# Sharing eight ring rows between chunks: an activation on ScalarE replaced by a DMA issued by SyncE

## The chip, the cores and the metric

The kernel runs on one core of a Trainium2 chip. The metric is the device time of one launch in microseconds, the median of several runs. The engines are TensorE (PE; PEld is its weight load), VectorE (DVE), ScalarE (ACT), GpSimd (POOL) and SyncE (SP), which here only issues DMAs.

## The reference

A window-attention block (`_L0_conv_ref`) is followed by a modulated deformable convolution with batch norm, ReLU and residual (`_L1_conv_ref`). The change touches the second. In short, for x of 8 x 16 x 64 x 64:

```python
om = conv3x3(x, w_off) + b_off                  # 27 channels: off_y, off_x, mask for 9 taps
py = off_y + row + ky                           # where each tap samples
px = off_x + col + kx
sampled = bilinear(x, py, px) * sigmoid(mask)   # zero outside the image
out = einsum('bckhw,ock->bohw', sampled, w) + b
out = relu(batchnorm(out) * gamma + beta) + x
```

## The kernel before

The attention part fills the first 220 us or so and writes its result, padded, to `xp` in SBUF (128 partitions: 8 images of 16 channels).

The deformable part works on pairs of images (4 pairs, index g), each pair in 8 chunks of 8 image rows: 32 chunks, numbered s. A chunk is 4 steps of 2 rows (SPC = 4), a step is numbered n. Bilinear sampling is done with hat functions: a sample's weight on column c is relu(1 - |px - c|), the same for rows.

For each step:

- SP loads the px coordinates of two rows from a DRAM scratch tensor, broadcast over 64 partitions, once for each of the two images (`load_px`, L409 to L414: two DMAs of 64 partitions x 4608 bytes). Four line buffers hold 8 rows, so the load for a step of the next chunk is issued as soon as the same line of this chunk has been used (`load_next`, L427: it waits on `wt_ready`, then issues).
- ACT turns them into horizontal hats: Abs in place (L1168), then Relu into `wt` (L1171), in `hats`. The Relu waits for the taps of two steps before, as `wt` has two buffers.
- PE multiplies hats with image rows that already hold x times the tap's weights (`taps`, `step_taps`, recorded as L1337), in three groups of PSUM banks.
- DVE multiplies each group with the vertical weights (L910), and two steps later sums what POOL has folded (L619, L622) into the output (L921).
- POOL and ACT also make the vertical weights, once a chunk (L581, L589, L1201, L1206).

The image rows stand in `imgf`/`img4`: a row is 144 floats (9 taps x 16 outputs) in each of the 128 partitions, 576 bytes. Two ring halves of 16 rows begin at `RING`; a chunk reads the half s % 2. The second 8 rows of a half are made new for each chunk: PE multiplies 8 rows of x (`xr`, copied from `xp` by SP in `copy_rows`, L399 to L407) by the weights `wgr` in three rounds (`next_rows`, `slot_round`), and ACT evacuates them (`slots_out`, L1187). The first 8 rows are the same as the second 8 of the other half, so they are copied: `share_rows` (L1208), on ACT as the activation L1216, in the third of a chunk's four steps (`chunk_weights`, L1218). For the first chunk of a pair they come from rows kept at `FIRSTS`. The copy's end increments `shared`; PE waits for it at the head of a chunk (`rows_in`, L1669), and ACT waits for it before it overwrites the source with the rows of the next round (`chunk_weights`).

`copy_rows(s + 1)` stands in SP's queue behind the loads of lines 0 and 2 of chunk s and ahead of those of lines 4 and 6. It copies the rows of x (264 KB), and for 8 of the chunks also `wgr` (72 KB), which are the same for all chunks of a pair. PE waits for both, on semaphores of their own, at the head of the next chunk (`next_rows`, L1662).

SP's queue is in order. In the first 16 chunks it also carries, every other chunk, the stores of coordinates of the second half of the images (L361) and small copies of `xp` for the offset convolution (`copy_few`, L391, which increments `xs_in[0]`). In the seven chunks that begin with s = 20 it carries `gather_unit` (L441 to L455): after each chunk's loads, it reads a unit's place from SBUF into registers and issues seven small DMAs, for samples that fall outside the band.

PE's work in a chunk is in program order: wait for the copy, image rows of the next chunk (round 0), step 0, offsets or far work, step 1, round 1, step 2, round 2, step 3. ACT's is: hats of step 0; hats of step 1, evacuation of round 0, Abs of the vertical weights; hats of step 2, the copy, Relu of the vertical weights; hats of step 3, evacuation of rounds 1 and 2.

Of the kernel before, what the change touches and what calls it, by code (L numbers as in the profile page):

```python
# [9 lines left out]
ACT = mybir.ActivationFunctionType  # L10
# [14 lines left out]
NCH = HW // CH  # L25
RPC = CH // W
# [17 lines left out]
STEPS, SPC = H // 2, RPC // 2  # L44
# [8 lines left out]
RING, FIRSTS = TOP, TOP + 4 * RPC  # L53
FEW = (RPC + 2) * (W + 2)
# [73 lines left out]
def build(nc, x, wpack, rpack, boff, consts, selc, out):  # L128
    ctx = ExitStack()
    with ctx:  # L130
# [3 lines left out]
        def sem(name):  # L134
            return ctx.enter_context(nc.semaphore(name))
# [9 lines left out]
        xp = sb("xp", [P, XROWS * (W + 2)])  # L145
# [6 lines left out]
        wg = sb("wg", [P, PAIRS, KK * C])  # L152
# [44 lines left out]
        wgr = cut(2 * KK * C).rearrange("p (u a) -> p u a", u=2)  # L197
# [49 lines left out]
        imgf = img.rearrange("p (r a) -> p r a", a=KK * C)  # L247
# [18 lines left out]
        def done(n, per=1):  # L266
            return (n + 3) * per
# [28 lines left out]
        om_ready, om_out, tr_ready, py_out, mk_out = sem("om_ready"), sem("om_out"), sem("tr_ready"), sem("py_out"), sem("mk_out")  # L296
        slot_ready = sem("slot_ready")
        xs_in = [sem("xs_in%d" % j) for j in range(4)]
        shared, xr_in, wg_in = sem("shared"), [sem("xr_in0"), sem("xr_in1")], [sem("wg_in0"), sem("wg_in1")]
        px_stored = [sem("px_stored0"), sem("px_stored1")]  # L300
        zeros_ready = sem("zeros_ready")

# [71 lines left out]
        def _(sp):  # L374
# [16 lines left out]
            def copy_few(n):  # L391

                if n >= 1:
                    sp.wait_ge(om_ready, done(NCH + n - 1))
                for g, xs in zip((1, 3), xs_few):
                    for kx in range(3):
                        a = (XPAD - 1 + n * RPC) * (W + 2) + kx
                        sp.dma_start(xs[32 * kx:32 * (kx + 1), 0:FEW - kx], xp[32 * g:32 * (g + 1), a:a + FEW - kx]).then_inc(xs_in[0], 16)

            def copy_rows(s):  # L400

                if s >= 2:
                    sp.wait_ge(slot_ready, done(3 * (s - 2) + 2))
                a = ((s + 1) % NCH * RPC + RPC + XPAD - TOP) * (W + 2)
                sp.dma_start(xr[s % 2].rearrange("p r c -> p (r c)"), xp[:, a:a + RPC * (W + 2)]).then_inc(xr_in[s % 2], 16)
                if s < 2 or (s + 1) % NCH < 2:
                    sp.dma_start(wgr[:, s % 2, :], wg[:, (s + 1) // NCH, :]).then_inc(wg_in[s % 2], 16)  # L407

            def load_px(g, y, line, loaded):  # L409

# [5 lines left out]
            for n in range(NCH):  # L416
                sp.wait_ge(om_out, done(n))
                store_px(sp, n, 0)
                if n == 1:
                    sp.wait_ge(px_stored[0], stored_by(0))  # L420
                    for line in range(0, PXR, GR):
                        load_px(0, line, line, px_in)
                if n == 4:
                    copy_few(0)
                    copy_rows(0)

            def load_next(s):  # L427

                g, c = (s + 1) // NCH, (s + 1) % NCH
                if s == 0:  # L430
                    for u in range(2):
                        sp.wait_ge(px_stored[u], stored_by(NCH - 2 + u))
                if s == AHEAD - 1:
                    sp.wait_ge(px_stored[0], stored_by(2 * NCH - 1))
                for line in range(0, RPC, GR):
                    sp.wait_ge(wt_ready, done(s * SPC + line // GR))
                    load_px(g, c * RPC + line, line, px_in)
                    if line == GR:
                        if s + 1 < PAIRS * NCH - 1:
                            copy_rows(s + 1)  # L440

            def gather_unit(s):

# [581 lines left out]
        def _(act):  # L1025
            a = nc.scalar
# [4 lines left out]
            for half in range(2):  # L1031
                act.dma_start(bcol[W * half:W * half + 2 * OC, :], boff[2 * OC * half:2 * OC * (half + 1), :]).then_inc(b_in, 16)
            for s, n in ((k_out, 2), (q_staged, 4), (ln_ready, 2), (q_out, 2), (v_out, 2), (exp_ready, 2), (vt_out, 6), (pt_out, 4),
                         (ye_out, 2), (sg_ready, 2), (row_out, 2), (fi_out, 2), (mk_out, 2), (py_out, 2), (g_im_out, 6), (ab_ready, 2), (wt_ready, 2), (shared, 1), (g_ab, 2), (g_wt, 2), (z_ready, 2)):
                act.sem_inc(s, n)
            act.wait_ge(warm_ready, 1)
            a.activation(small[:, 63:64], small[:, 62:63], ACT.Sqrt)
# [167 lines left out]
                rows = aw4[:, bass.ds(RPC * yc, RPC)].rearrange("p r k j -> p (r k j)")  # L1205
                a.activation(rows, rows, ACT.Relu, bias=1.0, scale=-1.0).then_inc(ready, 1)  # L1206

            def share_rows(s):  # L1208

                src, dst = FIRSTS + RPC * (s // NCH), RING + 2 * RPC * ((s + 1) % 2)  # L1210
                if s % NCH < NCH - 1:
                    src = RING + 2 * RPC * (s % 2) + RPC
                act.wait_ge(row_out, done(3 * s - 1))
                act.wait_ge(fi_out, 3 * 4 + 5)
                act.wait_ge(t_ready, 3 + 3 * SPC * s)
                a.activation(imgf[:, dst:dst + RPC, :], imgf[:, src:src + RPC, :], ACT.Copy).then_inc(shared, 1)  # L1216

            def chunk_weights(g, c, u, last):  # L1218
                s = g * NCH + c
                end = c == NCH - 1  # L1220
                slot = RING + 2 * RPC * ((s + 1) % 2) + RPC
                for i in range(SPC):
                    hats(s * SPC + i, i, s + 1)
                    if i in (1, 3) and not (last and end):
                        b = i // 2
                        act.wait_ge(t_ready, 3 + 3 * SPC * s)
                        act.wait_ge(shared, s + 1)
                        slots_out(3 * s + b, slot + 3 * b, b, slot_bank(s, b))
                    if i == 2 and s < AHEAD and s % 2 == 1:
                        samples_out(NCH + s // 2, 7)  # L1230
                    if i == 2 and not (last and end):
                        share_rows(s)
                    if i == 1 and not (last and end):
                        act.wait_ge(ad_ready, s + 2)
                        act.sem_inc(act_turn, 1)
                        away(0 if end else c + 1, aa_ready)
                    if i == 2 and not (last and end):
                        act.wait_ge(aa_ready, s + 2)
                        act.sem_inc(act_turn, 1)
                        vertical_hat(0 if end else c + 1, ar_ready)  # L1240
                if not (last and end):
                    slots_out(3 * s + 2, slot + 6, 2, slot_bank(s, 2))
# [92 lines left out]
        def _(pe):  # L1335
# [264 lines left out]
            def between_in_loop(n, u):  # L1600

                if u == 0:
                    pe.wait_ge(xs_in[0], 16 * 6 * (n + 2))
                    turn(n)
                    offsets(7, xs_few, 0)
                else:
                    to_samples(n + NCH, 7, 0)
# [54 lines left out]
            def next_rows(s, j, e, b, bank):  # L1662

                if b == 0:
                    pe.wait_ge(xr_in[e], j * 16 + 16)
                    pe.wait_ge(wg_in[e], (j + e >> 2) * 16 + 16)
                slot_round(3 * s + b, e, b, bank)

            def rows_in(s, j, e):  # L1669

                pe.wait_ge(row_out, done(3 * s - 1))
                pe.wait_ge(shared, s + 1)

            def two_chunks(j, offsets_too):

# [111 lines left out]
```

## Time and profile before

| | us |
|---|---|
| median of 3 runs | 768.67 |
| lowest, highest | 764.63, 771.67 |
| the profiled execution | 764.63 |
| its span, first to last instruction | 762.7 |
| busy: PE, DVE, ACT, POOL | 627.5, 593.1, 555.4, 512.3 |
| mean granted clock of TensorE | 0.95 of full speed |

The profile is of one execution. A row of groups reads: line, engine, operation, out<-in by the program's names, shapes, count; then busy us and mean ns of one; then idle time of the engine before them and who ended it. `region` holds most tiles (image rows, hats, weights), `x` what was x0's space, `PS` is PSUM. A DMA has a row where it is issued, and the view of DMAs says how long after that its data had landed. KB are of 1024 bytes, GB/s of 10^9. The DMA share is the mean busy share of the 16 DMA engines; it can come out slightly above 1.

### The profile page before, as it was taken

To read this page: it belongs to the slowest core of one execution; us is meant where nothing else is said; L and a number is where in the kernel's file an instruction comes from. 1 tells how busy PE (TensorE), PEld (TensorE's weight loads), DVE (VectorE), ACT (ScalarE), POOL (GpSimd) and SP (SyncE) were. 2 spreads that over 40 slices of the span, in tenths; PEclk is the share of its full clock that TensorE was granted. 3 is DMA by queue.
4 is the path that set the end of the run, shared out by engine and by line. 5 is a ranking of instruction groups with operands and counts; after the bars stand their busy time and mean duration, and the time that the engine had idled before them with its cause. 6 is when DMAs were issued, how large, how long until landed. Compare 5 with 4: busy or idle time off the path is not lost. (4 is left out here: it accounts for less than half of the span.)

```text
span 762.7 us, 31118 instructions
## 1 busy us (share of the span) xinstructions
PE 627.5 (82%) x12632; PEld 458.7 (60%) x12632; DVE 593.1 (78%) x910; ACT 555.4 (73%) x869; POOL 512.3 (67%) x469
## 2 busy tenths in 40 slices
PE   5998999997699987999899999788777788788632
PEld 1334666665335566777777777666666676678522
DVE  2386877786432277999999999989999989888935
ACT  2565767767213398899999999968979998997615
POOL 4035445542141168899999999969889989887820
PEclk9999999999699999999999999989999999998967
DMA  5000000000067279889889999958768999986202
GB/s 184 1 0 1 2 1 0 0 0 2 0 145 171 62 170 225 194 197 235 211 208 230 212 205 222 211 125 202 191 142 194 218 197 211 207 197 156 58 2 111
DMA packets 47306, 101.11 MB, mean 133 GB/s; under 512 B 22271, under 2 KB 23423, under 8 KB 46976
## 3 DMA queue, kind: packets, MB, share of 16 engines
q1 hardware_dynamic: 45378, 99.55, 55.2%
q8 instruction: 45, 0.74, 0.4%
q10 hardware_dynamic: 1854, 0.58, 0.4%
q14 instruction: 29, 0.24, 0.1%
HBM read 79.47 MB, written 3.28 MB: 108 GB/s over the span
## 5 line engine op out<-in xcount | busy, mean ns | idle before, releaser
L1337 PE MATMUL PS<-region 64*64 64x112 f32 (+4 forms) x11152 | 438.6, 274 | 70.5 <-DVE region L910 23.5
L1337 PEld LDWEIGHTS PS<-region 64*64 64x64 f32 (+2 forms) x11152 | 350.2, 137 | 139.1 <-issue 103.5
L910 DVE TENSOR_TENSOR region<-PS,region 128x672 f32<-128x672 f32 x384 | 307.0, 851 | 36.5 <-PE PS L1337 32.2
L619 POOL TENSOR_TENSOR region<-region 128x960 f32<-128x960 f32 x128 | 240.2, 1876 | 35.9 <-DVE region L910 35.6
L1171 ACT ACTIVATE region<-region 128x1152 f32<-128x1152 f32 x128 | 149.1, 1165 | 22.7 <-PE PS L1337 10.9
L1168 ACT ACTIVATE region<-region,cst 128x1152 f32<-128x1152 f32 x128 | 159.4, 1246 | 2.2 <-DMA region<-px_scratch 2.1
L622 POOL TENSOR_TENSOR region<-region 128x320 f32<-128x320 f32 x128 | 117.9, 921 | 10.0
L921 DVE TENSOR_REDUCE region<-region 128x32 f32<-128x736 f32 x128 | 116.2, 908 | 0.0
L542 POOL TENSOR_TENSOR region<-region,cst 128x512 f32<-128x512 f32 x32 | 33.9, 1058 | 64.2 <-PE PS L1424 59.6
L1187 ACT ACTIVATE region<-PS 128x432 f32<-128x432 f32 (+1 forms) x93 | 44.0, 480 | 23.9 <-PE PS L1337 23.7
L581 POOL TENSOR_TENSOR region<-x,cst 128x504 f32<-128x504 f32 x32 | 34.4, 1075 | 24.0 <-ACT x L1298 12.1
L1095 ACT ACTIVATE region<-PS 128x512 f32<-128x512 f32 x32 | 19.1, 597 | 35.8 <-PE PS L1432 35.8
L589 POOL TENSOR_TENSOR region<-region 128x504 f32<-128x504 f32 x32 | 34.0, 1064 | 11.1 <-ACT region L1206 11.1
L1216 ACT ACTIVATE region<-region 128x1152 f32<-128x1152 f32 x31 | 35.7, 1152 | 0.0
L740 DVE RECIPROCAL region<-PS 128x16 f32<-128x16 f32 x32 | 8.3, 258 | 30.5 <-PE PS L1337 30.5
L767 DVE SCALAR_TENSOR_TENSOR PS<-region,wr,PS 128x504 f32<-128x504 f32 (+3 forms) x40 | 29.0, 725 | 0.0
L1432 PEld LDWEIGHTS PS<-cst,region 128*128 128x128 f32 x160 | 16.9, 140 | 18.9 <-issue 14.2
L1432 PE MATMUL PS<-cst,region 128*128 128x128 f32 x160 | 24.3, 282 | 3.1 <-ACT region L1101 2.1
L1337 PE MATMUL PS<-two,bd 128*128 128x512 f32 x48 | 23.6, 652 | 1.8 <-DVE two L843 1.1
L519 POOL COPY region<-region 128x32 f32<-128x32 f32 x8 | 2.3, 293 | 33.7 <-ACT region L1051 33.7
L1337 PE MATMUL PS<-region,bd 128*128 128x512 f32 x48 | 24.0, 624 | 1.1 <-ACT region L1057 1.0
L871 DVE SCALAR_TENSOR_TENSOR two<-PS,bcol,cst 128x512 f32<-128x512 f32 x16 | 11.9, 746 | 16.4 <-PE PS L1337 16.4
(140 smaller groups left out, 660.4 us busy)
## 6 DMA issues: line engine op xcount, KB each, us to landing
region<-px_scratch SPq DMA_DIRECT2D x256, 288.0 KB, 5.4
region<-xp SPq DMA_DIRECT2D x31, 264.0 KB, 6.4
out<-region SPq DMA_DIRECT2D x4, 512.0 KB, 3.0
x<-xp SPq DMA_DIRECT2D x16, 82.5 KB, 2.3
x<-xp SPq DMA_DIRECT2D x16, 82.4 KB, 2.2
x<-xp SPq DMA_DIRECT2D x16, 82.2 KB, 2.1
cst<-in_consts SPq DMA_DIRECT2D x1, 1102.5 KB, 9.4
x<-in_x SPq DMA_DIRECT2D x1, 1024.0 KB, 11.4
```

The lines of the kernel that those rows point to most:

```text
L581: pool.tensor_tensor(aw4[:, rows], py4[:, rows, bass.ds(g, 1), :].rearrange("p r g k -> p (r g) k").unsqueeze(3).to_broadcast([P, RPC, KK, ...
L589: pool.tensor_tensor(aw4[:, rows], aw4[:, rows], mk4[:, rows, bass.ds(g, 1), :].rearrange("p r g k -> p (r g) k").unsqueeze(3).to_broadcas ...
L619: pool.tensor_tensor(two_rows[:, :, :, 0:NA - FOLD], two_rows[:, :, :, 0:NA - FOLD], two_rows[:, :, :, FOLD:NA], ALU.add).then_inc(half_re ...
L622: pool.tensor_tensor(two_rows[:, :, :, 0:FOLD - KEEP], two_rows[:, :, :, 0:FOLD - KEEP], two_rows[:, :, :, KEEP:FOLD], ALU.add).then_inc(f ...
L910: v.tensor_tensor(uu[:, 2 * u:2 * u + 2, :, lo:hi], PS[:, banks:banks + 2, 0:(hi - lo) * C].rearrange("p h (a o) -> p h o a", o=C), awf[:, ...
L921: v.tensor_reduce(totals(2 * (n % STEPS), n // STEPS), uu[:, b:b + 2, :, 0:KEEP], AX.X, ALU.add).then_inc(os_ready, 1)
L1168: a.activation(rows, rows, ACT.Abs, bias=c_("negx")).then_inc(ab_ready, 1)
L1171: a.activation(wt[:, i % 2].rearrange("p q k s -> p (q k s)"), rows, ACT.Relu, bias=1.0, scale=-1.0).then_inc(wt_ready, 1)
L1187: a.activation(img4[:, :, bass.ds(slot, ROUNDS[b]), :].rearrange("p k r o -> p r k o"), PS[:, bank, 0:KK * C * ROUNDS[b]].rearrange("p (r ...
L1216: a.activation(imgf[:, dst:dst + RPC, :], imgf[:, src:src + RPC, :], ACT.Copy).then_inc(shared, 1)
L1337: return nc.tensor.matmul(o, l, r, start=start, stop=stop)
L1432: ins = nc.tensor.transpose(PS[:, 6, P * t:P * (t + 1)] if t < 4 else PS[:, 7, 0:P], ee[:, u, P * t:P * (t + 1)], ident)
```

## The change

The activation L1216 is removed from ACT. `share_rows` moves to SP's queue, as one DMA from SBUF to SBUF of 128 partitions x 8 rows x 576 bytes, with the same three waits, issued between the loads of line 2 and `copy_rows(s + 1)`. It increments one of two semaphores by the chunk's parity. `wgr` is now copied with every chunk's rows, and rows and weights share one semaphore per buffer. `copy_few` gets a semaphore of its own.

```diff
--- before.py
+++ after.py
@@ -296,7 +296,7 @@
         om_ready, om_out, tr_ready, py_out, mk_out = sem("om_ready"), sem("om_out"), sem("tr_ready"), sem("py_out"), sem("mk_out")
         slot_ready = sem("slot_ready")
         xs_in = [sem("xs_in%d" % j) for j in range(4)]
-        shared, xr_in, wg_in = sem("shared"), [sem("xr_in0"), sem("xr_in1")], [sem("wg_in0"), sem("wg_in1")]
+        few_in, shared_in, xr_in = sem("few_in"), [sem("shared_in0"), sem("shared_in1")], [sem("xr_in0"), sem("xr_in1")]
         px_stored = [sem("px_stored0"), sem("px_stored1")]
         zeros_ready = sem("zeros_ready")
 
@@ -395,7 +395,7 @@
                 for g, xs in zip((1, 3), xs_few):
                     for kx in range(3):
                         a = (XPAD - 1 + n * RPC) * (W + 2) + kx
-                        sp.dma_start(xs[32 * kx:32 * (kx + 1), 0:FEW - kx], xp[32 * g:32 * (g + 1), a:a + FEW - kx]).then_inc(xs_in[0], 16)
+                        sp.dma_start(xs[32 * kx:32 * (kx + 1), 0:FEW - kx], xp[32 * g:32 * (g + 1), a:a + FEW - kx]).then_inc(few_in, 16)
 
             def copy_rows(s):
 
@@ -403,8 +403,7 @@
                     sp.wait_ge(slot_ready, done(3 * (s - 2) + 2))
                 a = ((s + 1) % NCH * RPC + RPC + XPAD - TOP) * (W + 2)
                 sp.dma_start(xr[s % 2].rearrange("p r c -> p (r c)"), xp[:, a:a + RPC * (W + 2)]).then_inc(xr_in[s % 2], 16)
-                if s < 2 or (s + 1) % NCH < 2:
-                    sp.dma_start(wgr[:, s % 2, :], wg[:, (s + 1) // NCH, :]).then_inc(wg_in[s % 2], 16)
+                sp.dma_start(wgr[:, s % 2, :], wg[:, (s + 1) // NCH, :]).then_inc(xr_in[s % 2], 16)
 
             def load_px(g, y, line, loaded):
 
@@ -423,6 +422,7 @@
                 if n == 4:
                     copy_few(0)
                     copy_rows(0)
+            sp.sem_inc(shared_in[1], 16)
 
             def load_next(s):
 
@@ -436,8 +436,20 @@
                     sp.wait_ge(wt_ready, done(s * SPC + line // GR))
                     load_px(g, c * RPC + line, line, px_in)
                     if line == GR:
+                        share_rows(s)
                         if s + 1 < PAIRS * NCH - 1:
                             copy_rows(s + 1)
+
+            def share_rows(s):
+
+                src, dst = FIRSTS + RPC * (s // NCH), RING + 2 * RPC * ((s + 1) % 2)
+                if s % NCH < NCH - 1:
+                    src = RING + 2 * RPC * (s % 2) + RPC
+                if s >= 1:
+                    sp.wait_ge(row_out, done(3 * s - 1))
+                sp.wait_ge(fi_out, 3 * 4 + 5)
+                sp.wait_ge(t_ready, 3 + 3 * SPC * s)
+                sp.dma_start(imgf[:, dst:dst + RPC, :].rearrange("p r a -> p (r a)"), imgf[:, src:src + RPC, :].rearrange("p r a -> p (r a)")).then_inc(shared_in[s % 2], 16)
 
             def gather_unit(s):
 
@@ -1031,7 +1043,7 @@
             for half in range(2):
                 act.dma_start(bcol[W * half:W * half + 2 * OC, :], boff[2 * OC * half:2 * OC * (half + 1), :]).then_inc(b_in, 16)
             for s, n in ((k_out, 2), (q_staged, 4), (ln_ready, 2), (q_out, 2), (v_out, 2), (exp_ready, 2), (vt_out, 6), (pt_out, 4),
-                         (ye_out, 2), (sg_ready, 2), (row_out, 2), (fi_out, 2), (mk_out, 2), (py_out, 2), (g_im_out, 6), (ab_ready, 2), (wt_ready, 2), (shared, 1), (g_ab, 2), (g_wt, 2), (z_ready, 2)):
+                         (ye_out, 2), (sg_ready, 2), (row_out, 2), (fi_out, 2), (mk_out, 2), (py_out, 2), (g_im_out, 6), (ab_ready, 2), (wt_ready, 2), (g_ab, 2), (g_wt, 2), (z_ready, 2)):
                 act.sem_inc(s, n)
             act.wait_ge(warm_ready, 1)
             a.activation(small[:, 63:64], small[:, 62:63], ACT.Sqrt)
@@ -1205,16 +1217,6 @@
                 rows = aw4[:, bass.ds(RPC * yc, RPC)].rearrange("p r k j -> p (r k j)")
                 a.activation(rows, rows, ACT.Relu, bias=1.0, scale=-1.0).then_inc(ready, 1)
 
-            def share_rows(s):
-
-                src, dst = FIRSTS + RPC * (s // NCH), RING + 2 * RPC * ((s + 1) % 2)
-                if s % NCH < NCH - 1:
-                    src = RING + 2 * RPC * (s % 2) + RPC
-                act.wait_ge(row_out, done(3 * s - 1))
-                act.wait_ge(fi_out, 3 * 4 + 5)
-                act.wait_ge(t_ready, 3 + 3 * SPC * s)
-                a.activation(imgf[:, dst:dst + RPC, :], imgf[:, src:src + RPC, :], ACT.Copy).then_inc(shared, 1)
-
             def chunk_weights(g, c, u, last):
                 s = g * NCH + c
                 end = c == NCH - 1
@@ -1224,12 +1226,10 @@
                     if i in (1, 3) and not (last and end):
                         b = i // 2
                         act.wait_ge(t_ready, 3 + 3 * SPC * s)
-                        act.wait_ge(shared, s + 1)
+                        act.wait_ge(shared_in[(s + 1) % 2], 16 * (s // 2 + 1))
                         slots_out(3 * s + b, slot + 3 * b, b, slot_bank(s, b))
                     if i == 2 and s < AHEAD and s % 2 == 1:
                         samples_out(NCH + s // 2, 7)
-                    if i == 2 and not (last and end):
-                        share_rows(s)
                     if i == 1 and not (last and end):
                         act.wait_ge(ad_ready, s + 2)
                         act.sem_inc(act_turn, 1)
@@ -1600,7 +1600,7 @@
             def between_in_loop(n, u):
 
                 if u == 0:
-                    pe.wait_ge(xs_in[0], 16 * 6 * (n + 2))
+                    pe.wait_ge(few_in, 16 * 6 * (n + 1))
                     turn(n)
                     offsets(7, xs_few, 0)
                 else:
@@ -1662,14 +1662,13 @@
             def next_rows(s, j, e, b, bank):
 
                 if b == 0:
-                    pe.wait_ge(xr_in[e], j * 16 + 16)
-                    pe.wait_ge(wg_in[e], (j + e >> 2) * 16 + 16)
+                    pe.wait_ge(xr_in[e], j * 32 + 32)
                 slot_round(3 * s + b, e, b, bank)
 
             def rows_in(s, j, e):
 
                 pe.wait_ge(row_out, done(3 * s - 1))
-                pe.wait_ge(shared, s + 1)
+                pe.wait_ge(shared_in[1 - e], j * 16 + 16)
 
             def two_chunks(j, offsets_too):
```

## Rows read from the trace of the kernel before

**Rows 1.** The page: busy tenths in 40 slices of 19.07 us.

```profile
DVE  2386877786432277999999999989999989888935
ACT  2565767767213398899999999968979998997615
POOL 4035445542141168899999999969889989887820
...
PEclk9999999999699999999999999989999999998967
DMA  5000000000067279889889999958768999986202
```

**Rows 2.** Windows: length, busy us of each engine (instructions), granted clock, DMA share, GB/s.

```profile
core 0: us, PE busy (x) PEld busy (x) DVE busy (x) ACT busy (x) POOL busy (x), PEclk, DMA share, GB/s
256.15:256.85 0.70, 0.70 (x16) 0.69 (x16) 0.00 (x0) 0.47 (x2) 0.00 (x0) 1.00 0.89 285
320.00:480.00 160.00, 147.74 (x3934) 116.58 (x3936) 156.10 (x202) 150.18 (x177) 154.47 (x119) 1.00 0.92 214
496.00:560.00 64.00, 50.97 (x1380) 42.34 (x1381) 59.57 (x77) 52.62 (x59) 54.82 (x42) 0.93 0.75 177
560.00:656.00 96.00, 74.82 (x2170) 65.00 (x2170) 87.01 (x109) 84.00 (x94) 88.82 (x68) 0.96 0.86 189
656.00:724.00 68.00, 54.33 (x1642) 49.44 (x1634) 60.68 (x76) 55.27 (x62) 57.83 (x43) 0.92 0.63 154
```

**Rows 3.** Groups of DVE, 320 to 480 us (columns as in part 5 of the page).

```profile
L910 DVE TENSOR_TENSOR region<-PS,region 128x672 f32<-128x672 f32 x143 | 113.7, 851 | 3.9 <-PE PS L1337 2.4
L921 DVE TENSOR_REDUCE region<-region 128x32 f32<-128x736 f32 x47 | 42.7, 909 | 0.0
```

**Rows 4.** The copy on the page, and copies in the chain that ended last (start, us).

```profile
L1216 ACT ACTIVATE region<-region 128x1152 f32<-128x1152 f32 x31 | 35.7, 1152 | 0.0
...
599.27 1.15 ACT region L1216
...
613.83 1.15 ACT region L1216
...
628.10 1.15 ACT region L1216
...
703.61 1.15 ACT region L1216
```

**Rows 5.** DMA issues, 320 to 480 us: count, KB each, median us to landing.

```profile
region<-px_scratch SPq DMA_DIRECT2D x94, 288.0 KB, 5.5
region<-xp SPq DMA_DIRECT2D x12, 264.0 KB, 6.4
...
region<-wg SPq DMA_DIRECT2D x3, 72.0 KB, 6.1
```

**Rows 6.** Timelines of SP and of ACT, 411 to 419 us (start, us, engine).

```profile
411.03 0.60 SPq L405 DMA_DIRECT2D region<-xp  x1
...
418.18 0.41 ACT L1187 ACTIVATE region<-PS 128x288 f32<-128x288 f32 x1 [0.62 <-PE PS L1337]
```

**Rows 7.** Timeline of SP, 613 to 629 us; waits, 560 to 656 us.

```profile
613.33 2.53 SPq L412 DMA_DIRECT2D region<-px_scratch  x4
615.91 0.59 SPq L405 DMA_DIRECT2D region<-xp  x1
616.55 2.55 SPq L412 DMA_DIRECT2D region<-px_scratch  x4
620.43 1.64 SPq L448 DMA_DIRECT2D x<-px_scratch  x2
...
626.45 2.53 SPq L412 DMA_DIRECT2D region<-px_scratch  x4
...
PE PS L1337 <- DMA region<-xp: 8.1, 4, 3.4
...
PE PS L1337 <- DMA region<-wg: 4.1, 2, 2.8
```

## The prediction

> **What bounds the kernel now.** I read the profiled execution: span 762.7 us, run 764.63 us, which is 4.04 us under the median of the three runs shown (768.67). The forecast is made against that execution and then moved by 4.04 us.
>
> First the slices of the page [rows 1]. From the sixteenth slice to the thirty-sixth, DVE, ACT and POOL stand at 7 to 9 tenths with few exceptions, and the DMA engines mostly at 8 or 9. This is the loop over 32 chunks, from 272 to 724 us. Four resources that are nearly full at once mean that taking work from one gains nothing unless it is the one that sets the pace, and giving work to another can cost.
>
> Then the windows [rows 2]. From 320 to 480 us (first half: two image pairs) DVE is busy 156.10 of 160 us, ACT 150.18, POOL 154.47, and the DMA share is 0.92 at 214 GB/s. From 560 to 656 us (the far units are gathered) DVE is at 87.01 of 96 and the DMA share is 0.86. From 656 to 724 us DVE is at 60.68 of 68, DMA 0.63, and the granted clock 0.92.
>
> The groups of DVE in 320:480 [rows 3] give the period: L910 has 143 products, 12 a chunk, so 11.92 chunks in 160 us, or 13.43 us a chunk. Per chunk DVE does 12 x 0.851 + 4 x 0.909 = 13.85 us by means that overlap a little at their ends; it idles 3.9 us in the whole stretch. DVE sets the pace there, and ACT doesn't: it has 9.8 us idle in 160. The DMA engines are the next: 0.92 x 13.43 = 12.35 us of work a chunk, 1.08 us free.
>
> **The change, part by part.**
>
> 1. *The copy leaves ACT.* 31 copies of 1.15 us, 35.7 us in all [rows 4]. Beside a DVE that is busy 97.6% of the stretch, the 16 in the first half bring at most DVE's 3.9 us of idle time; I take nothing. In the second half ACT is on the chain that ended last, and I count seven copies on it between 586 and 704 us, of which four rows stand [rows 4]; four of the seven lie before 656 us, three behind. I take 1.15 us for each: -4.6 and -3.4 us. What is late next behind a removed copy is the following hat of the same ACT queue (L1206, L1168), then SP's load of coordinates behind it.
>
> 2. *The same bytes go through the DMA engines.* The copy is 128 partitions of 8 rows of 144 floats, 4608 bytes each: twice a load of coordinates, which is 288.0 KB [rows 5], so 576 KB. The weights of the rows, 72.0 KB [rows 5], were sent for 8 chunks and are now sent for all 31. Together 648 KB or 0.664 MB in 23 chunks, 576 KB in the others. No row shows this transfer, so it is bounded by its neighbours. Low end: the first transfer of image rows, also SBUF to SBUF over 128 partitions and alone on the engines, moved 285 GB/s at a share of 0.89 [rows 2], 320 GB/s at full share: 2.07 us. High end: the mixture of the loop, 214 GB/s at 0.92 [rows 2], 233 GB/s at full share: 2.85 us. I take 2.3 us, nearer to the first row, which is the same path. Then DMA work is 12.35 + 2.3 = 14.65 us a chunk against a period of 13.43: 1.22 us over. The bounds give 14.42 and 15.20, so 1.0 and 1.8 us over. The stretch 272:496 holds 16 chunks; the first has a lighter load, so 15 x 1.2 = **+18 us** (15 to 27). There is no cover: the 1.08 us that was free is used in this sum. If the transfers slip wholly beside the others it is 0, which is the other end.
>
> The Trainium skill (SBUF — State Buffer, "Door 1: The DMA port swizzle (why `[64,N]` ≈ `[32,N]`)") says that a transfer to partitions 0..63 reaches 8 of the 16 ports, about 218 GB/s, and one to all 128 reaches 16, 436 GB/s. By that figure the added bytes would move in an estimated 1.5 us, and the copy would partly use ports that the loads of coordinates leave idle. The sum above would then be 13.9 us, or +6 us over 15 chunks. The trace has 320 GB/s for the transfer over 128 partitions.
>
> 3. *SP issues more.* Each chunk has one DMA_DIRECT2D for the copy and mostly one for weights, about 0.60 us apiece like L405 [rows 6]. They stand after the loads of lines 0 and 2, ahead of the image rows and of the loads of lines 4 and 6. The three waits that move to SP (rows evacuated, first images, taps of the chunk before) have been satisfied by then, since SP has just waited for hats that come later on ACT and PE; I take 0 for them. In most chunks SP has room. While the far units are gathered it hasn't: from the load at 613.33 to the same load at 626.45, SP works through 13.12 us with hardly a gap [rows 7], while the period is 14.27 us (the copies at 613.83 and 628.10 [rows 4]). With 1.2 us more its own cycle is 14.3.
>
> 4. *Image rows come later.* They are issued 0.6 us later and drain behind 576 KB, about 2.1 us: 2.7 us. In the first half there was slack: issued at 411.03 [rows 6], landed 6.4 us later by the median [rows 5], at 417.4, and needed after the step whose rows ACT took over at 418.18 [rows 6], plus one step of DVE of 3.3 us (3 x 0.851 + 0.909, overlapping), near 421.4. That is 4.0 us of slack, 1.3 us with the change: enough until the engines queue. In the gathering phase there is none: PE waited 8.1 us for image rows and 4.1 us for their weights, six waits [rows 7]. 2.7 us more comes into the loop every other chunk, since a late start of one chunk also gives the next transfer more time: 7 x 2.7 / 2 = **+9.5 us** (0, if a queue that is late anyway hides it, to 19 if it counts every time).
>
> 5. *The semaphores* (one for the small rows, two for copies, one shared by rows and weights) cost nothing that a row shows: the same waits on landings instead of on ACT. ACT's evacuation and PE's start of a chunk now wait for the landing of the copy; it is issued ahead of the image rows and shares their slack.
>
> Sum: 18 + 9.5 - 4.6 - 3.4 = +19.5 us. 764.63 + 19.5 = 784.1, and with 4.04: **788.2 us**.
>
> **The rivals.**
>
> A, the forecast: the DMA engines become the bound of the first half. For it: they are at 0.92 over 160 us [rows 2], and 18% more bytes can't fit at the rates shown. Against it: the rate may rise with a friendlier mix. 788.2 us, own range 778 to 802.
>
> B, the copy slips in and ACT's relief counts. The landings stay under the slack of 4.0 us, DVE regains 3.9 us [rows 3], and the seven copies on the chain give 8.0 us [rows 4]. 768.67 - 11.9 = 756.8 us. It decides where the added transfer costs under 1.08 us of DMA time a chunk net of what it overlaps. The low-end row, 2.07 us, is twice that. The skill's rule on ports in step 2 leans this way, since loads over 64 partitions leave half of the ports idle.
>
> C, no change: part of the transfer is hidden (0.3 us a chunk left over, +4.5 us), SP's lateness costs half of mine (+4.7), and ACT gives back 8.0. 768.67 + 1.2 = 769.9 us.
>
> D, image rows are late in every chunk, not only while gathering: PE stops at the head of each, as in the six waits of 2.0 us each [rows 7]. Over half of the other 24 chunks, 12 x 2.0 = 24 us comes on top of A, and a PE that stops was granted less clock (0.92 to 0.96 in the stretches with stops, 1.00 without [rows 2]). 812 us.
>
> That the change doesn't do what it says is excluded for the copy itself: it leaves ACT's list. What can remain is its wait: if the landing is later than ACT's turn, ACT stands idle where it copied. That is inside A and D.
>
> **How the numbers follow.** A 0.55, B 0.15, C 0.17, D 0.13. The time is A's, 788.2. The range leaves out a part of B below and of D above: 762 to 811. A measurement of this kernel tells apart about 1%, that is 7.7 us: slower by over 1% (above 776.4) is nearly all of A (0.53) and D, 0.66. Faster by over 1% (below 761.0) is most of B, 0.13. Within 1%: 0.21.
>
> **What would show it.** Right if the DMA share of 320:480 is 0.98 or more, DVE's busy share there falls from 0.976 to about 0.90 with waits on PE, the median landing of coordinates grows from 5.5 us to 7 or more, ACT shows waits for them in the first half where it had none, and the far-unit phase has a period near 15 us with longer waits of PE for image rows. Wrong if the DMA share stays near 0.92 with the same period (B), or if the rate at full share climbs to 260 GB/s and more, so that more bytes take no more time. Wrong in its size if the time is lost at one kind of wait, PE for image rows, with DMA engines that have gaps (D).

## The result, and the profile after

The changed kernel takes 798.64 us (median of 4 runs, 797.23 to 802.63), the kernel before 766.65 us (median of 4, 762.99 to 771.67). The ratio is 1.042, 95% interval 1.035 to 1.050: slower by 32 us. The forecast was 788.2 us, range 762 to 811; it was +19.5 us on a median of 768.67, so the size of the change was put at three fifths of what came. The profiled execution took 798.62 us with a span of 796.7 us, 34.0 us more than the one shown of before.

Lines have moved: L922 is the product (before L910), L933 the sum, L1180 and L1183 the hats, L1199 the evacuation of image rows, L411 the load of coordinates, L452 the new DMA. First the slices of the page after, 19.9 us each:

```profile
DVE  2377877786421476999899998898987888869935
ACT  2656676665214665988778887586867877868514
...
PEclk9999999998899998999999999899998998989956
DMA  4000000000275496999999998978979989988302
```

Against [rows 1], the DMA engines stand at 9 tenths nearly throughout the first half (slices 17 to 24), while DVE and ACT lose some. Then the windows (columns as in [rows 2]):

```profile
320.00:480.00 160.00, 144.20 (x3786) 114.90 (x3780) 151.42 (x195) 134.16 (x162) 150.25 (x115) 0.98 1.02 252
592.00:688.00 96.00, 75.96 (x1991) 67.36 (x1990) 80.56 (x100) 73.04 (x82) 81.58 (x63) 0.88 0.93 220
688.00:760.00 72.00, 50.10 (x1568) 45.59 (x1567) 61.60 (x76) 48.44 (x55) 58.82 (x44) 0.95 0.71 177
```

From 320 to 480 us the share of the DMA engines is 1.02, where it was 0.92 [rows 2]: they are full. Their rate is 252 GB/s, so 247 at full share, where it was 233. DVE is busy 151.42 of 160 us, not 156.10, and ACT 134.16, not 150.18. The relief of ACT is there, and it turns into idle time. While the far units are gathered (592 to 688), the granted clock is 0.88.

Groups of DVE and DMA issues of that window, columns as in [rows 3] and [rows 5]:

```profile
L922 DVE TENSOR_TENSOR region<-PS,region 128x672 f32<-128x672 f32 x138 | 110.0, 850 | 8.6 <-PE PS L1337 7.0
L933 DVE TENSOR_REDUCE region<-region 128x32 f32<-128x736 f32 x46 | 41.8, 908 | 0.0
```

```profile
q1 hardware_dynamic: 15313, 40.34, 102.0%
...
region<-px_scratch SPq DMA_DIRECT2D x92, 288.0 KB, 6.9
region<-region SPq DMA_DIRECT2D x12, 576.0 KB, 7.7
region<-xp SPq DMA_DIRECT2D x12, 264.0 KB, 7.1
region<-wg SPq DMA_DIRECT2D x12, 72.0 KB, 8.3
```

138 products are 11.5 chunks, 13.91 us each, against 13.43 [rows 3]. Work of the DMA engines is 1.02 x 13.91 = 14.19 us a chunk, against 12.35: the change added 1.84 us. Coordinates land 6.9 us behind their issue (5.5 before), the copy after 7.7, the weights, which are last in the queue, after 8.3.

Waits of the whole loop after (who waited for whom: us, times, longest):

```profile
ACT region L1199 <- PE PS L1337: 72.4, 40, 6.9
...
DVE region L922 <- PE PS L1337: 62.6, 57, 5.0
PE PS L1337 <- issue: 45.5, 24, 5.8
...
PE PS L1337 <- DMA region<-wg: 18.9, 10, 3.2
```

DVE waits 62.6 us for PE, and ACT waits 72.4 us for PE's image rows. PE itself waits 18.9 us for the weights, the last transfer of the group that starts a chunk, and 45.5 us for nothing that the profile names. Before, the stops of the second kind were 21.1 us, and PE's waits for image rows and weights 12.2 [rows 7]:

```profile
PE PS L1337 <- issue: 21.1, 23, 3.3
```

So PE is what stops. One stop of the unnamed kind, and three windows around it:

```profile
303.39 2.85 PE L1337 MATMUL PS<-region 64*64 64x112 f32 x46 [5.76 <-issue]
```

```profile
297.00:300.00 3.00, 0.64 (x24) 0.42 (x16) 2.44 (x3) 2.90 (x4) 2.09 (x2) 1.00 0.99 205
300.00:303.00 3.00, 0.00 (x0) 0.00 (x0) 0.00 (x0) 0.95 (x1) 0.68 (x1) 0.86 0.72 182
303.00:306.00 3.00, 2.61 (x46) 2.60 (x48) 1.25 (x2) 0.40 (x1) 0.00 (x0) 0.50 0.22 50
```

PE stands for 5.76 us, and when it starts again the granted clock is 0.50 for 3 us, which is 1.2 GHz instead of 2.4. The 46 matmuls behind it take 2.85 us, 62 ns each, where the 122 that start at 293.76 us took 3.87 us, 32 ns each. A stop costs more than its length.

Where the 34.0 us lie: a chunk has 12 products of DVE, so the starts of every twelfth product give the length of each chunk in both traces. Summed by stage (us):

| chunks | before | after | difference | forecast |
|---|---|---|---|---|
| 0 and 1 | 31.4 | 38.7 | +7.4 | |
| 2 to 15 | 191.5 | 198.5 | +6.9 | +18 with 0 and 1 |
| 16 to 19 | 62.7 | 67.6 | +4.9 | 0 |
| 20 to 26 (far units) | 98.8 | 109.0 | +10.2 | +9.5 - 4.6 |
| 27 to 31 | 71.1 | 73.8 | +2.8 | -3.4 |
| ahead of and behind the loop | | | +1.8 | 0 |

In chunks 2 to 15 the loss isn't even: nine of the fourteen have their old length to within 0.1 us, and five (6, 7, 8, 13 and 14) carry it all. The landings say why. From chunk 3 to chunk 7 the weights land 6.8, 7.5, 8.3, 9.0, then 9.8 and 10.4 us behind their issue: the queue falls a little further behind in each chunk and uses up slack that costs nothing. Then PE stops for it:

```profile
390.68 1.76 PE L1337 MATMUL PS<-region 64*64 64x144 f32 x19 [2.43 <-DMA region<-wg]
```

In chunk 9 they land after 6.4 us again, and the lag grows anew to 11.0 us in chunk 14. So the overload is small in each chunk and is paid in bursts.

### The profile page after: what moved, and what is told of

The parts are those of the page before. It is cut to its first block and busy times, and to the rows that moved or that the text cites. A ratio compares the mean times of both kernels' runs of the same rounds, so it can differ in the third digit from the quotient of the medians.

```text
span 796.7 us, 31101 instructions
## 1 busy us (share of the span) xinstructions
PE 640.0 (80%) x12632; PEld 474.0 (59%) x12632; DVE 594.9 (75%) x910; ACT 523.4 (66%) x838; POOL 511.9 (64%) x469
## 5 line engine op out<-in xcount | busy, mean ns | idle before, releaser
L1337 PE MATMUL PS<-region 64*64 64x112 f32 (+4 forms) x11152 | 448.4, 281 | 90.8 <-issue 43.4
L1337 PEld LDWEIGHTS PS<-region 64*64 64x64 f32 (+2 forms) x11152 | 363.9, 141 | 155.8 <-issue 129.6
L922 DVE TENSOR_TENSOR region<-PS,region 128x672 f32<-128x672 f32 x384 | 308.5, 851 | 67.0 <-PE PS L1337 62.6
L1183 ACT ACTIVATE region<-region 128x1152 f32<-128x1152 f32 x128 | 149.1, 1165 | 38.6 <-PE PS L1337 28.2
L1180 ACT ACTIVATE region<-region,cst 128x1152 f32<-128x1152 f32 x128 | 159.3, 1245 | 0.4 <-DMA region<-px_scratch 0.3
L933 DVE TENSOR_REDUCE region<-region 128x32 f32<-128x736 f32 x128 | 116.1, 907 | 0.0
L1199 ACT ACTIVATE region<-PS 128x432 f32<-128x432 f32 (+1 forms) x93 | 44.7, 481 | 72.4 <-PE PS L1337 72.4
L601 POOL TENSOR_TENSOR region<-region 128x504 f32<-128x504 f32 x32 | 33.9, 1061 | 11.1 <-ACT region L1218 11.1
L1432 PEld LDWEIGHTS PS<-cst,region 128*128 128x128 f32 x160 | 16.9, 140 | 18.5 <-issue 14.2
L883 DVE SCALAR_TENSOR_TENSOR two<-PS,bcol,cst 128x512 f32<-128x512 f32 x16 | 11.9, 746 | 16.4 <-PE PS L1337 16.4
L740 DVE TENSOR_REDUCE region<-PS 128x8 f32<-128x512 f32 x32 | 21.8, 680 | 2.3 <-PE PS L1337 2.3
```

Of the source, the lines that this page charges most:

```text
L601: pool.tensor_tensor(aw4[:, rows], aw4[:, rows], mk4[:, rows, bass.ds(g, 1), :].rearrange("p r g k -> p (r g) k").unsqueeze(3).to_broadcas ...
L922: v.tensor_tensor(uu[:, 2 * u:2 * u + 2, :, lo:hi], PS[:, banks:banks + 2, 0:(hi - lo) * C].rearrange("p h (a o) -> p h o a", o=C), awf[:, ...
L933: v.tensor_reduce(totals(2 * (n % STEPS), n // STEPS), uu[:, b:b + 2, :, 0:KEEP], AX.X, ALU.add).then_inc(os_ready, 1)
L1180: a.activation(rows, rows, ACT.Abs, bias=c_("negx")).then_inc(ab_ready, 1)
L1183: a.activation(wt[:, i % 2].rearrange("p q k s -> p (q k s)"), rows, ACT.Relu, bias=1.0, scale=-1.0).then_inc(wt_ready, 1)
L1199: a.activation(img4[:, :, bass.ds(slot, ROUNDS[b]), :].rearrange("p k r o -> p r k o"), PS[:, bank, 0:KK * C * ROUNDS[b]].rearrange("p (r ...
```

## The experiments

Theories at the start. T, throughput: the bytes on the DMA engines set the time, with a threshold where the free time ends. L, lateness: the last transfer at the head of a chunk comes late, whatever the load. S: SP's extra issues and waits. Later C: PE's own code, which also comes by DMA (the queue "instruction" in the view of DMAs), arrives late behind the copies. Each median stands beside that of the kernel before on the same chip.

**e1: weights only when they change.**

```diff
-                sp.dma_start(wgr[:, s % 2, :], wg[:, (s + 1) // NCH, :]).then_inc(xr_in[s % 2], 16)
+                if s < 2 or (s + 1) % NCH < 2:
+                    sp.dma_start(wgr[:, s % 2, :], wg[:, (s + 1) // NCH, :]).then_inc(xr_in[s % 2], 16)
+                else:
+                    sp.sem_inc(xr_in[s % 2], 16)
```

> The changed kernel, but the weights of the image rows (72 KB) are sent for 8 chunks only, as before. Theory L (lateness: PE stops at the head of a chunk for the last of copy, rows and weights to land, and is granted less clock behind the stop): the last landing comes about 0.9 us earlier (0.6 us of issue, 0.3 us of transfer) at the dozen stops, so 8 to 14 us less than the 798.6 us of the changed kernel. Theory T (throughput: the bytes on the DMA engines set the period): 0.3 us a chunk in the first half, 2 to 5 us less.

Measured 795.78 us, ratio 1.039 (1.034 to 1.045): 2.9 us less than the changed kernel. That is T's size, not L's, but the intervals of the two ratios (1.034 to 1.045, 1.035 to 1.050) overlap, so this run alone doesn't tell them apart. The weights are a small part.

**e2: one ring row of eight by DMA.**

```diff
-                sp.dma_start(imgf[:, dst:dst + RPC, :].rearrange("p r a -> p (r a)"), imgf[:, src:src + RPC, :].rearrange("p r a -> p (r a)")).then_inc(shared_in[s % 2], 16)
+                sp.dma_start(imgf[:, dst:dst + 1, :].rearrange("p r a -> p (r a)"), imgf[:, src:src + 1, :].rearrange("p r a -> p (r a)")).then_inc(shared_in[s % 2], 16)
```

> The changed kernel, but the DMA copies one of the eight ring rows (72 KB instead of 576 KB); the other seven keep old values, which changes the output and no time of any other instruction. L and T both expect most of the loss back, 20 to 30 us under 798.6, since both blame the bytes. A third theory, S (SP's extra issues and the waits placed in its queue), expects the time to stay within 6 us of 798.6.

Measured 768.64 us beside 767.21, ratio 1.001 (0.997 to 1.005). The whole loss goes with the bytes. All issues, semaphores and waits of the change are still in this kernel, so S falls. ACT's relief is in it too (2.5 us, by e4 below), so issues, weights and the one row together may cost as much as that.

**e3: copy and image rows ahead of line 2's loads.**

```diff
                     sp.wait_ge(wt_ready, done(s * SPC + line // GR))
-                    load_px(g, c * RPC + line, line, px_in)
                     if line == GR:
                         share_rows(s)
                         if s + 1 < PAIRS * NCH - 1:
                             copy_rows(s + 1)
+                    load_px(g, c * RPC + line, line, px_in)
```

> The changed kernel with the same transfers, but SP issues the copy, the image rows and the weights ahead of the two loads of line 2 instead of behind them. They land 1.2 us (issue) plus about 2.4 us (576 KB) earlier, the loads of line 2 later by about as much as they were ahead. L: the stops at the heads of chunks nearly vanish, 15 to 25 us under 798.6. T: the same bytes, so within 4 us of 798.6.

Measured 790.31 us, ratio 1.030 (1.025 to 1.036): 8.3 us less, which is more than T and less than L expected. Waits in its trace:

```profile
ACT region L1180 <- DMA region<-px_scratch: 42.4, 19, 5.0
...
PE PS L1337 <- DMA region<-wg: 18.0, 12, 3.6
```

The stops for the weights are still there (18.0 us), and ACT now waits 42.4 us for coordinates where it waited 0.3 us. Whoever is last in the queue pays. That is what a full resource looks like; the order gave a quarter of the loss back and no more.

**e4: ACT's relief alone.** The kernel before, with one ring row copied on ACT instead of eight.

```diff
-                a.activation(imgf[:, dst:dst + RPC, :], imgf[:, src:src + RPC, :], ACT.Copy).then_inc(shared, 1)
+                a.activation(imgf[:, dst:dst + 1, :], imgf[:, src:src + 1, :], ACT.Copy).then_inc(shared, 1)
```

> The kernel before, but ACT copies one ring row of eight (144 instead of 1152 elements per partition; the output changes for that). This is ACT's relief alone, about 0.85 us for each of 31 copies, with no byte more on the DMA engines. The forecast priced relief at 8.0 us for the seven copies on the chain: 5 to 8 us under the kernel before. If ACT is nowhere the pace setter: within 2 us of it.

Measured 763.19 us beside 767.21, ratio 0.997 (0.993 to 1.000): 2.5 us by the ratio, between 0 and 5, so neither expectation was met well. L1216 still takes 0.31 us here, so 0.85 of its 1.15 us are gone; scaled up to the whole copy the upper end is 6.9 us. The forecast's price of 8.0 us is outside.

**e5: image rows one step earlier.** As e1, and in `load_next`:

```diff
+                    if line == 0 and s + 1 < PAIRS * NCH - 1:
+                        copy_rows(s + 1)
                     if line == GR:
                         share_rows(s)
-                        if s + 1 < PAIRS * NCH - 1:
-                            copy_rows(s + 1)
```

> The changed kernel with the weights sent 8 times only (as in e1) and the image rows issued behind the load of line 0, one step or 3.3 us earlier; the copy stays behind the load of line 2. L: PE's waits for rows and weights go, the copy's own landing stays, 5 to 12 us under the 795.8 us of e1. T: the bytes are the same, within 4 us of e1.

Measured 805.84 us beside 765.85, ratio 1.053 (1.046 to 1.061). Both were wrong: it is slower than e1 by some 10 us. From 320 to 480 us:

```profile
320.00:480.00 160.00, 139.44 (x3614) 112.25 (x3607) 142.91 (x184) 126.56 (x152) 140.53 (x108) 0.96 1.01 232
```

The engines are as full as in the changed kernel (1.01), but move 232 GB/s instead of 252. e1, which sends the same bytes in the other order, also moved 252 GB/s at 1.02. The order of the transfers in the queue changed their rate, with no byte added. Against L: image rows came earlier, and the time rose.

**e6: weights with every chunk, in the kernel before** (the waits on `wg_in`, which go as in the change, are left out here).

```diff
-                if s < 2 or (s + 1) % NCH < 2:
-                    sp.dma_start(wgr[:, s % 2, :], wg[:, (s + 1) // NCH, :]).then_inc(wg_in[s % 2], 16)
+                sp.dma_start(wgr[:, s % 2, :], wg[:, (s + 1) // NCH, :]).then_inc(xr_in[s % 2], 16)
```

> The kernel before, copy on ACT, with the weights of the image rows sent for every chunk on the semaphore of the rows. The other part of the change alone. From e1, which got 2.9 us back: 0 to 4 us over the kernel before, by both theories (0.3 us of transfer a chunk where 1.08 us were free; 0.6 us later landings where the slack was 4.0 us).

Measured 766.63 us beside 765.85, ratio 1.003 (0.999 to 1.007). As expected.

**e7: four ring rows of eight by DMA** (as e2, with 4).

> The changed kernel, but the DMA copies four of the eight ring rows (288 KB; the other four keep old values). The dose between e2 (768.6 us) and the changed kernel (798.6). T, a threshold: about half of the added work fits in the 1.08 us that were free, so 769 to 776 us. L, in proportion to the length of the transfer that the last landing stands behind: half of the loss, 781 to 786 us.

Measured 777.10 us beside 765.85, ratio 1.017 (1.010 to 1.024): 1 us over T's range and 4 us under L's. By the starts of DVE's products, chunks 0 to 15 and 16 to 31 take:

| rows by DMA | chunks 0 to 15 | chunks 16 to 31 |
|---|---|---|
| none (before) | 222.9 | 232.6 |
| 1 (e2) | 223.9 | 237.8 |
| 4 (e7) | 223.5 | 243.7 |
| 8 (after) | 237.2 | 250.5 |

```profile
320.00:480.00 160.00, 148.44 (x3945) 116.46 (x3941) 156.16 (x201) 137.67 (x165) 154.49 (x119) 1.00 0.97 224
```

```profile
320.00:480.00 160.00, 148.46 (x3948) 116.52 (x3942) 156.10 (x202) 137.66 (x164) 154.42 (x119) 1.00 0.99 239
```

The first row is e2, the second e7. In the first half the threshold is plain: at a share of 0.97 and of 0.99, DVE is busy 156 us as before, and nothing is lost; at 1.02 it is 151.42. In the second half the time grows with the dose, although the share there is 0.71 to 0.93 by the windows even in the changed kernel. A single execution has some 3 us of play there (e6 and e8, which take no longer than the kernel before, show 235.4 and 236.1), so e2's row says little, e7's and the last say it.

**e8: image rows one step earlier, in the kernel before** (the edit of e5 on that kernel's `copy_rows`).

> The kernel before, with the image rows issued behind the load of line 0 instead of line 2, 3.3 us earlier. L: the six waits of PE for rows and weights while the far units are gathered (12.2 us) go, 5 to 12 us under the kernel before. T: nothing is short of DMA work, within 2 us.

Measured 764.87 us beside 765.85, ratio 1.001 (0.998 to 1.004). Of the waits of PE for rows and weights from 560 to 656 us, 12.2 us in [rows 7], 0.2 us are left, but the time is the same:

```profile
PE PS L1337 <- ACT region L1171: 12.5, 13, 2.0
```

PE waits for hats instead, 12.5 us, where it waited 0.8 us for them. The waits that I had priced were not what set the pace of that stage.

**e9 and e10: the copy by DMA in some chunks only.** e9 keeps ACT's copy in chunks 0, 1, 15 to 21 and 27 to 30, e10 in all others. ACT's copy increments the same semaphore by 16. The diff is e10's; e9 has the other chunks in BY_DMA.

```diff
+BY_DMA = (0, 1) + tuple(range(15, 22)) + tuple(range(27, 31))
...
-                        share_rows(s)
+                        if s in BY_DMA:
+                            share_rows(s)
...
+                    if i == 2 and not (last and end) and s not in BY_DMA:
+                        copy_on_act(s)
```

The reason to try it: in the profile after, PE has 17 stops of 1 us or more in the loop that are put down to nothing, and 16 of them, 40.0 us, end 1.3 to 1.7 us behind the end of a packet of the queue "instruction" (q8, 16 KB). Before, it was all 10, 16.3 us. For the stop that ended at 303.39, the DMA view of 300.6 to 302.6 us:

```profile
q8 instruction: 1, 0.02, 3.6%
```

> The changed kernel, but in chunks 0, 1, 15 to 21 and 27 to 30 the copy is done by ACT again (12 or 13 chunks, where PE runs code that it has not run before, and the DMA queue of instructions brings it a block of 16 KB every 5 us); the other chunks, where PE loops, keep the DMA. Theory C (PE's code arrives late behind the copies: its long stops in the profile after end about 1 us behind the end of an instruction block) expects two thirds of the loss to go: 776 to 782 us. Theory T (each copy by DMA costs its share of the DMA engines' time): 18 of 31 copies remain, 782 to 788 us.

> The complement: DMA copies only in chunks 0, 1, 15 to 21 and 27 to 30, ACT in all others. C: most of the loss stays, 784 to 790 us. T: 13 of 31 copies, 777 to 782 us.

Measured beside 768.15: e9 785.02 us, ratio 1.028 (1.019 to 1.038); e10 779.96 us, ratio 1.021 (1.012 to 1.030). e9 has 18 copies by DMA and loses 16.9 us by the medians (21 by the ratio), e10 has 13 and loses 11.8 (16 by the ratio): 0.9 to 1.2 us for each copy in both. Both lie in T's ranges and outside C's.

That does not make C idle, as the traces show. PE runs code for the first time in chunks 0, 1, 16 to 21 and 28 to 31 (the first pass of each of its two loops, and the chunks that are written out), and repeats it in the others. By the starts of DVE's products, with PE's stops in them (us, one execution each):

| | 12 chunks with new code | unnamed stops there | 20 chunks with repeated code | waits for landings there |
|---|---|---|---|---|
| before | 179.3 | 19.5 | 276.2 | 11.4 |
| e2 | 184.4 | 30.0 | 277.3 | 12.2 |
| e7 | 186.1 | 34.5 | 281.1 | 12.6 |
| after | 199.1 | 44.4 | 288.6 | 18.9 |
| e9 | 182.6 | 25.6 | 294.8 | 29.5 |
| e10 | 194.1 | 35.9 | 276.0 | 11.8 |

Of the 34.0 us, 19.8 lie in the chunks with new code, where the unnamed stops grew by 24.9 us and waits for landings did not grow, and 12.4 in the others (a single execution has some 3 us of play: e6 and e8 show 180.3 and 183.4, 276.4 and 273.9). e10 loses only in the first kind (+14.8, -0.2), e9 mostly in the second (+3.3, +18.6). So the loss sits where the copies by DMA are, and it is paid in two ways: by image rows and weights that land late, and by PE's code that arrives late. The bytes are the cause of both. e9 missed C's range since its repeated chunks lost more than those of the changed kernel, not since the code waits stayed.

**e12: PE's first loop written out, in the kernel before.**

```diff
-            with pe.Fori(0, AHEAD // 2) as j:
+            for j in range(AHEAD // 2):
                 two_chunks(j, True)
```

> The kernel before with the same arithmetic and the same transfers, copy on ACT; only PE's loop over the first 16 chunks is written out, so that PE's code is brought in all through the first half, beside DMA engines at a share of 0.92. C: stops of PE behind instruction blocks appear there, 8 to 25 us over the kernel before. T and L: no byte of data more, within 3 us of it.

Measured 786.88 us beside 768.15, ratio 1.027 (1.016 to 1.038). Queues, and then the window, from 320 to 480 us:

```profile
q8 instruction: 28, 0.46, 1.3%
```

```profile
320.00:480.00 160.00, 133.61 (x3674) 108.85 (x3670) 145.57 (x187) 140.56 (x168) 142.92 (x110) 0.98 0.83 198
```

There are 28 blocks of code in this window, where the kernel before has one, and the loss lies in chunks 0 to 15: 240.6 us against 222.9. PE's unnamed stops in chunks 2 to 15 grew from 1.6 to 16.3 us. So PE's code, when it has to come beside DMA engines at a share of 0.83 to 0.92, does stop PE, which is the way of C. No run writes the loop out beside idle DMA engines, so what the code costs there is not known.

**e11: the copy as two DMAs of 64 partitions** (the waits on `shared_in`, doubled to match, are left out here).

```diff
-                sp.dma_start(imgf[:, dst:dst + RPC, :].rearrange("p r a -> p (r a)"), imgf[:, src:src + RPC, :].rearrange("p r a -> p (r a)")).then_inc(shared_in[s % 2], 16)
+                for h in range(2):
+                    part = slice(W * h, W * (h + 1))
+                    sp.dma_start(imgf[part, dst:dst + RPC, :].rearrange("p r a -> p (r a)"), imgf[part, src:src + RPC, :].rearrange("p r a -> p (r a)")).then_inc(shared_in[s % 2], 16)
```

> The changed kernel, with the copy as two DMAs of 64 partitions (288 KB each), like the loads of coordinates, instead of one of 128. In the profile after, the DMA engines moved 252 GB/s at a share of 1.02 where they moved 214 at 0.92 before: the copy brought a better rate with it. If that comes from reaching all partitions at once, the rate falls back to about 235 GB/s and the time rises by 6 to 14 us over 798.6; if not, only the extra issue of 0.6 us shows, within 4 us.

Measured 825.94 us beside 768.15, ratio 1.080 (1.071 to 1.089): 27 us over the changed kernel, about twice the upper end of what was expected. PE's waits for the weights grew from 18.9 to 44.0 us.

```profile
320.00:480.00 160.00, 135.73 (x3533) 109.93 (x3524) 140.43 (x180) 124.93 (x151) 137.48 (x106) 0.96 1.02 234
```

Same bytes, same share, 234 GB/s: the rate fell back, and the time went up with it. The second issue a chunk, 0.6 us of SP's time, is in this as well. The expected end was too small because it counted the first half alone; chunks 16 to 31 rise too, from 250.5 to 261.1 us. The Trainium skill (SBUF — State Buffer, "Can I just issue two DMAs to hit both halves?") says that only one transfer over all 128 partitions reaches all ports, and that two halves in flight serialize. By that rule, the runs agree: 252 GB/s with one transfer, 234 with two. e5 had the same fall with the copy whole, so the ports need not be all of it.

No run beat both kernels with the full computation; e6 and e8 are level with the kernel before.

## Why the prediction came out as it did

*The rival.* A, the DMA engines as the bound, was the likeliest and is what the runs show: e2 and e7 tie the loss to bytes, with a threshold in the first half, and e9 and e10 put it where the copies are. The share of 320:480 is 1.02 where I had asked for 0.98 or more, and coordinates land after 6.9 us where I had named 7. DVE fell to 0.946 busy, not to 0.90, and ACT's waits for coordinates, which I expected in the first half, did not come (0.3 us in the loop after): in this queue the weights and the rows are last, and PE pays. So D's picture is part of A here. A slip: the 18% more bytes that I wrote is the added DMA time, 2.3 of 12.35 us; the bytes are 0.66 MB on the 2.87 MB of a chunk (34.24 MB in 11.92 chunks), 23%.

*Step 2, the price of the transfer,* was too high: 2.3 us, bounds 2.07 and 2.85, measured 1.84, below the low end. I had named a friendlier mix as a risk and left it out of the sum; the rate at full share rose from 233 to 247 GB/s. The first half gained 14.3 us instead of 18, and half of that, 7.4 us, in chunks 0 and 1, where PE stops for 5.76 us and restarts at half clock; for the first I had assumed a lighter load. So +18 came near with its parts wrong: chunks 2 to 15 gained 6.9 us.

*Step 1, ACT's relief,* failed most clearly: -8.0 us by counting copies on the chain that ended last, 2.5 us (0 to 5) when measured alone in e4. A chain says what ran, not what happens when one of its pieces gets shorter.

*Steps 3 and 4, the gathering phase.* Net +4.9 forecast, +10.2 in the trace. A chunk takes 15.6 us there, near the 15 I had named, but not by the mechanism I gave, late image rows after late issues: e8 removed those very waits and gained nothing, and e2 kept the issues at no cost that the ratio shows. In chunks 22 to 26 PE's waits for landings hardly grew, from 11.4 to 11.9 us, while the stretch grew by 5.1 us; PE was busy 60.07 us there instead of 54.60, at a granted clock of 0.89 instead of 0.97. The other 5.2 us are in chunks 20 and 21, which have new code. That the loss goes with bytes is seen there too (e7's table).

*The term left out* is the rest of the second half, chunks 16 to 19 and 27 to 31: I had -3.4, the trace has +7.7. I had read the mean DMA share (0.75 and 0.63 [rows 2]) as room, and had no term for PE's code. All but one of these chunks have new code, and there the unnamed stops grew. Here is most of the 14.5 us between +19.5 and +34.0: 11.1 us of it. That the sum was not further off is in part luck: the first half and ACT's relief erred in opposite directions.

*Open.* Why the clock was lower in chunks 22 to 26 with hardly longer waits. How much of a loss behind late code is the stop and how much the clock after it; no run separates the two. Why the order in e5 lowered the rate is not settled either: in the changed kernel the copy and the image rows, both over 128 partitions, stand side by side, in e5 they don't; that is an argument, and no run isolates it.

## What to carry to other kernels

Before a copy moves from a busy engine to DMA, multiply the DMA share by the period: at 0.92 of 13.43 us there were 1.08 us to give, and a transfer that needs 1.8 can't be free. Then ask who else lives on these engines: here it was PE's own code, and stretches at a mean share well under 1 lost time by it. Price relief by making the piece shorter in an otherwise unchanged kernel (e4), not by counting it on the chain. And a dose series (none, 1, 4, 8 rows) tells a threshold from a proportional loss better than any single run.

## What the runs showed that was not expected

The rate of full DMA engines depends on the mix and its order: 252 GB/s with the copy in one transfer of 128 partitions, 234 in two of 64 (+27 us), 232 with the image rows moved away from the copy (e5). PE's code comes through the same 16 engines: writing out one loop, with no other work, cost 18.7 us (e12), and of the 34.0 us of the change 19.8 lie in the 12 chunks in which PE runs code for the first time. And a stop of 5.76 us was followed by a granted clock of 0.50.
